# Six weight tiles multiplied unrounded, rotary rows gathered, low parts on VectorE alone, mask and dense weight in two transfers each

### Which function is being tuned?

```python
x = x + (layernorm(x) @ (weight * blocks_on(mask)).T + bias)          # 512 -> 512, 32x32 blocks
n = layernorm(x)
q, k, v = n @ Wq, ctx @ Wk, ctx @ Wv       # Wq 512x4096, Wk and Wv 512x1024; 32 heads on 8 kv heads
q, k = rotary(q, pos), rotary(k, pos)      # rows of a 512-row cos/sin table
x = x + softmax(where(mask2 == 0, -1e9, q @ k.T / sqrt(128))) @ v @ Wo                # Wo 4096x512
g = softmax over the top 2 of 4 of layernorm(x) @ Wr.T
x = x + sum_e g_e * (layernorm(x) @ A_e.T @ B_e.T) * 4
```

### What was edited?

The kernel is rewritten in these points:

- Six tiles (k0, v0, k1, v1, o0, o1) are multiplied in plain fp32; 14 are rounded. Their low parts are all made by VectorE, in halves of 1024 columns, written over the raw tile. There are 13 raw buffers instead of 6 and 5 rounded ones instead of 4. A raw buffer is free when its tile is multiplied.
- Steps on TensorE are half tiles (high, low, whole), in new order strings.
- Probabilities, values and the unrounded tiles' rows are kept in plain fp32. Softmax sums come from the exponent instruction; the score scale and the second norm's deviation are multiplied into the query's cos/sin rows, so that the second norm only subtracts the mean.
- The cos/sin rows are gathered by an indirect transfer, and identity, block and tie constants are made on the chip; the table and constant loads (394 KB) and 64 KB of positions are gone.
- Mask and dense weight come in two transfers of 512 KB each, not four of 256 KB.
- The router multiplies by the differences of its rows (16 columns) and ranks from the signs.

```diff
-TILES = tiles("k0 v0 q0 q1 q2 q3 q4 k1 q5 q6 v1 o0 q7 o1 o2 o3 o4 o5 o6 o7")
-WHOLE = tiles("k0")
-RAW_SLOTS = 6
-SPLIT_SLOTS = 4
+TILES = tiles("k0 v0 q0 q1 q2 q3 k1 q4 v1 q5 q6 q7 o0 o1 o2 o3 o4 o5 o6 o7")
+WHOLE = tiles("k0 v0 k1 v1 o0 o1")
+RAW_SLOTS = 13
+HI_SLOTS = 5
...
 PE_ORDER = """
+    warm:16 fill_blocks:0 turn_x:0 add_bias:0 warm:3 fill_blocks:1 warm:4 dense:0 dense:1 dense:2 dense:3 whole_a:k0
+    whole_b:k0 turn_x:1 whole_a:v0 whole_b:v0 turn:k0 high_a:q0 low_a:q0 high_b:q0 turn_a:0 high_a:q1 low_b:q0
...
 POOL_ORDER = """
+    make_constants:0 inverse_std:0 gather_rope:0 inverse_std:1 rope_sum:k0 rope_sum:q0 rope_sum:q1 rope_sum:q2
+    normalise:0 rope_sum:q3 rope_sum:k1 normalise:1 rope_sum:q4 normalise:2 normalise:3 rope_sum:q5 rope_sum:q6
+    normalise:4 normalise:5 rope_sum:q7 normalise:6 normalise:7 inverse_std:2
...
-            for c in range(CH):
-                sp.dma_start(w_mask[:, c, :], wmask_in[c]).then_inc(d_wmask[c], 16)
+            for h in range(2):
+                sp.dma_start(w_mask[:, 2 * h:2 * h + 2, :], wmask_in[h]).then_inc(d_wmask[h], 16)
...
+            def whole(name, tile, h):
+                wait_operands(name, tile)
+                pe.wait_ge(*loaded(tile, h))
+                left = ctxT if tile[0] in "kv" else oT[:, tile[1] % 2, :, :]
+                for i in range(2):
+                    c = 2 * h + i
+                    start, stop = flags(name, tile, i, 2)
+                    mm = pe.matmul(target(tile), left[:, c, :], raw[raw_slot(tile)][:, c, :], start=start, stop=stop)
+                finish(name, tile, mm)
...
+            def centered(_):
+
+                dve.wait_ge(turned, TURNS.index(("x", 0)) + 1)
+                dve.tensor_scalar(xn[:, :], x1[:, :], mean_var[:, 0:1], None, ALU.subtract).then_inc(ln_out, 1)
...
+            def split_lo(tile, h):
+                dve.wait_ge(hi_done, HI_COUNT.index(("hi_" + "ab"[h], tile)) + 1)
+                cols = slice(2 * h, 2 * h + 2)
+                tt(flat(w_lo[raw_slot(tile)][:, cols, :]), flat(raw[raw_slot(tile)][:, cols, :]),
+                   flat(w_hi[:, hi_slot(tile), cols, :]).bitcast(F32), ALU.subtract).then_inc(lo_done, 1)
...
+                pool.indirect_dma_start(k_rope[:, :], None, table_in, bass.IndirectOffsetOnAxis(ap=pos[:, 0:1], axis=0)
+                                        ).then_inc(d_rope, 16)
...
-            def split_lo(tile, c):
-                pool.wait_ge(hi_done, 2 * SPLIT.index(tile) + 2)
-                pool.tensor_tensor(split_chunks(w_lo, tile, c, c + 1), raw_chunks(tile, c, c + 1),
-                                   split_chunks(w_hi, tile, c, c + 1).bitcast(F32), ALU.subtract).then_inc(lo_pool, 1)
```

More of the change, by code:

```diff
@@ L113 @@
+    attended_hi:7
 """
 DVE_ORDER = """
[L115 to L123, removed]
+    stats:0 reduce_mask:0 reduce_mask:1 normalised:0 reduce_mask:2 reduce_mask:3 mask_weight:0 mask_weight:1
+    mask_weight:2 mask_weight:3 prepare_cap:0 add_dense:0 stats:1 centered:0 scale_rope:0 rope:k0 rows_lo:0 lo_a:q0
@@ new lines, with first_and_last @@
+    normalise:0 rope_sum:q3 rope_sum:k1 normalise:1 rope_sum:q4 normalise:2 normalise:3 rope_sum:q5 rope_sum:q6
+    normalise:4 normalise:5 rope_sum:q7 normalise:6 normalise:7 inverse_std:2
+"""
+PE_TILE_STEPS = ("high_a", "high_b", "low_a", "low_b", "whole_a", "whole_b", "left", "right")
+def first_and_last(order):
+    first, last = {}, {}
+    for name, arg in steps(order):
+        if name in PE_TILE_STEPS:
+            first.setdefault(arg, name)
+            last[arg] = name
+    return first, last
@@ new lines @@
+FIRST_STEP, LAST_STEP = first_and_last(PE_ORDER)
+MULTIPLIED = [arg for name, arg in steps(PE_ORDER) if LAST_STEP.get(arg) == name]
+PROJ = [arg for name, arg in steps(PE_ORDER) if FIRST_STEP.get(arg) == name and arg[0] != "o"]
+OUT_STEPS = [(name, arg) for name, arg in steps(PE_ORDER) if name in PE_TILE_STEPS and arg[0] == "o"]
+LAST_OUT = OUT_STEPS[-1][1]
+ROUNDED = [t for t in dict.fromkeys(arg for name, arg in steps(ACT_ORDER) if name in ("hi_a", "hi_b"))]
+HI_COUNT = [(name, arg) for name, arg in steps(ACT_ORDER) if name in ("hi_a", "hi_b")]
@@ L145, in shape_constants @@
+LO_COUNT = [(name, arg) for name, arg in steps(DVE_ORDER) if name in ("lo_a", "lo_b")]
+ROPE = [arg for name, arg in steps(DVE_ORDER) if name == "rope"]
+TURNS = [("x", 0), ("x", 1)] + ROPE
+VALUES = [arg for name, arg in steps(ACT_ORDER) if name == "copy_values"]
+PROB_USES = [(name, arg) for name, arg in steps(PE_ORDER) if name in ("turn_probs", "turn_a")]
+ATTENDED_LO = [arg for name, arg in steps(DVE_ORDER) if name == "attended_lo"]
+def shape_constants():
     exponent = np.arange(0, HEAD_DIM, 2, dtype=np.float32) / np.float32(HEAD_DIM)
@@ L208, in build_program @@
     kT = sb("kT", [P, KV_HEADS, TOK])
-    v_hi, v_lo = (sb(n, [P, KV_HALVES, BANK], F32R) for n in ("v_hi", "v_lo"))
+    v = sb("v_sb", [P, KV_HALVES, BANK])
+    with nc.sbuf_tensor("w_attn_sb", [P, CH, EMBED], F32) as w_attn:
+        pass
+    by_cos, by_sin = (sb(n, [P, 2, GROUP, HEAD_DIM]) for n in ("by_cos", "by_sin"))
+    raw, w_lo = [], []
+    for s in range(RAW_SLOTS):
+        with nc.sbuf_tensor(f"raw{s}", [P, CH, BANK], F32) as slot:
+            raw.append(slot)
+        w_lo.append(sb(f"w_lo{s}", [P, CH, BANK], F32R))
@@ new lines, in build_program @@
+    w_hi = sb("w_hi", [P, HI_SLOTS, CH, BANK], F32R)
+    ident, blocks = (sb(n, [P, P]) for n in ("ident", "blocks"))
+    zeros = sb("zeros", [P, P])
+    x = sb("x_sb", [P, EMBED + 1])
+    rows = x[:, 0:EMBED]
+    y = rows
+    ones = sb("ones", [1, TOK])
+    pos_f, pos_wrap = sb("pos_f", [P, 1]), sb("pos_wrap", [P, 1])
+    pos = sb("pos", [P, 1], U32)
+    k_rope, q_rope = sb("k_rope", [P, 2 * HEAD_DIM]), sb("q_rope", [P, 2 * HEAD_DIM])
+    smask = sb("smask_sb", [P, TOK], I32)
+    cap = sb("cap", [P, TOK])
@@ L218, in build_program @@
-    w_hi, w_lo = (sb(n, [P, SPLIT_SLOTS, CH, BANK], F32R) for n in ("w_hi", "w_lo"))
-    by_cos, by_sin, rot = (sb(n, [P, 2, GROUP, HEAD_DIM]) for n in ("by_cos", "by_sin", "rot"))
     qT = sb("qT", [P, 2, CORE_BATCHES, GROUP, SEQ])
-    capped = sb("capped", [P, 2, SC_W])
+    with nc.sbuf_tensor("bias_sb", [1, EMBED], F32) as bias:
+        pass
     probs = sb("probs", [P, 2, SC_W])
-    pT_hi, pT_lo = (sb(n, [P, 2, SC_W], F32R) for n in ("pT_hi", "pT_lo"))
+    pT = sb("pT", [P, 2, SC_W])
@@ L224, in build_program @@
     minus_max, row_sum, row_inv = (sb(n, [P, 2, GROUP]) for n in ("minus_max", "row_sum", "row_inv"))
-    oT_hi, oT_lo = (sb(n, [P, 2, GROUP, TOK], F32R) for n in ("oT_hi", "oT_lo"))
+    with nc.sbuf_tensor("oT", [P, 2, GROUP, TOK], F32) as oT:
+        pass
+    oT_hi = sb("oT_hi", [P, 2, GROUP, TOK], F32R)
+    oT_lo = sb("oT_lo", [P, 2, GROUP, TOK], F32R)
     stats = sb("stats", [P, 2, 6])
@@ L232, in build_program @@
     arT = sb("arT", [P, CH, ER + EXPERTS])
+    pairT = sb("pairT", [P, CH, EXPERTS, EXPERTS])
+    tie = sb("tie", [P, EXPERTS, EXPERTS])
     bT = sb("bT", [ER, EMBED])
-    logit, shifted, rank, g_exp = (sb(n, [P, EXPERTS]) for n in ("logit", "shifted", "rank", "g_exp"))
+    ahead = sb("ahead", [P, EXPERTS, EXPERTS])
+    rank, below, g_exp = (sb(n, [P, EXPERTS]) for n in ("rank", "below", "g_exp"))
     chosen = sb("chosen", [P, EXPERTS, RANK])
-    before = sb("before", [P, EXPERTS, 2, EXPERTS])
@@ new lines, in build_program @@
+    ln_stats, ln_aggr, ln_var, ln_rstd, ln_out = (sem(n) for n in ("ln_stats", "ln_aggr", "ln_var", "ln_rstd", "ln_out"))
+    blocks_reduced, blocks_filled, w_masked, attn_filled, x1_done, x1_hi, x1_lo, q_rope_set, cap_step = (sem(n) for n in (
+        "blocks_reduced", "blocks_filled", "w_masked", "attn_filled", "x1_done", "x1_hi", "x1_lo", "q_rope_set", "cap_step"))
+    a_step, pair_set = sem("a_step"), sem("pair_set")
+    hi_done, lo_done, multiplied, v_copied, rope_read, rope_added, turned, turn_read = (sem(n) for n in (
+        "hi_done", "lo_done", "multiplied", "v_copied", "rope_read", "rope_added", "turned", "turn_read"))
@@ L273, in flat @@
+    f_gates, f_gated, f_y, f_out = (sem(n) for n in ("f_gates", "f_gated", "f_y", "f_out"))
     def flat(a):
@@ L279, in loaded, with hi_slot, raw_slot, done @@
         return d_raw[n % RAW_SLOTS][h], 16 * (n // RAW_SLOTS + 1)
-    def used(tile):
-        return (wo_filled, tile[1] + 1) if tile[0] == "o" else (proj_filled, PROJ.index(tile) + 1)
-    def split_before(n, chunk):
-        by_pool = sum(t in POOL_THIRDS for t in SPLIT[:n])
-        third = SPLIT[n] in POOL_THIRDS
-        on_dve = 2 * n - by_pool + 1 + (chunk >= 2 and not third)
-        on_pool = n + by_pool + (chunk >= 2 and third) + (chunk == 3)
-        return on_dve, on_pool
-    def raw_chunks(tile, first, end):
-        return flat(raw[:, TILES.index(tile) % RAW_SLOTS, first:end, :])
-    def split_chunks(w, tile, first, end):
-        return flat(w[:, SPLIT.index(tile) % SPLIT_SLOTS, first:end, :])
+    def hi_slot(tile):
```

(210 more changed lines are left out.)

581 lines of the change are left out of this document (227 added, 354 removed).

### Where does the old version spend its time?

The page is one execution under the profiler, slowest core; times in us unless marked ns, Lnnn a source line. Parts: engine busy times, 40 slices in busy tenths (PEclk is TensorE's granted clock), DMA queues, the critical chain, the costliest instruction groups (busy, mean ns, idle before and its releaser), DMA issues.

```text
span 124.9 us, 2147 instructions; the slowest of 8 cores (122.5 to 124.9 us)
## 1 busy us (share of the span) xinstructions
PE 106.5 (85%) x528; PEld 79.8 (64%) x528; DVE 93.1 (75%) x163; ACT 63.5 (51%) x110; POOL 75.0 (60%) x55
## 2 busy tenths in 40 slices
PE   5928999998829999599974999979489999999790
PEld 5913645675528867488843778848267877779650
DVE  0349915699999999999998968999964669423442
ACT  0005200895292287499894849949564885110210
POOL 0100000189909899999999999999999394000100
PEclk9997569999999999999999599999985999999997
DMA  3899999999999999999931899895000000000002
GB/s 72 195 310 293 304 333 310 348 345 324 358 336 318 306 310 314 291 339 308 297 146 35 306 324 281 234 303 207 3 0 5 0 0 0 0 0 0 5 3 84
DMA packets 8230, 24.80 MB, mean 199 GB/s; under 512 B 917, under 2 KB 1557, under 8 KB 8218
## 3 DMA queue, kind: packets, MB, share of 16 engines
q1 hardware_dynamic: 8218, 24.67, 61.9%
HBM read 24.40 MB, written 0.26 MB: 197 GB/s over the span
## 4 chain that ended last, share of the span: by engine, by line
PE 37%; DVE 19%; issue 15%; POOL 13%; ACT 7%; DMA 5%; SPq 1%; DVEq 0%; POOLq 0%; ACTq 0%
DVE w_lo L663 9%; POOL w_lo L890 6%; PE wo_ps L388 6%; PE wo_ps L395 5%; PE wo_ps L389 5%; ACT w_hi L574 5%; DMA w_mask_sb<-w_mask 5%; PE score_ps L518 4%; POOL rot L885 4%; DVE by_sin L702 2%; PE turn_ps L373 2%; PE score_ps L434 2%; POOL probs L901 2%; PE wo_ps L500 1%; PE score_ps L512 1%
## 5 line engine op out<-in xcount | busy, mean ns | idle before, releaser
L890 POOL TENSOR_TENSOR w_lo<-raw,w_hi 128x512 fp32r<-128x512 f32 x30 | 46.8, 1581 | 3.4 <-ACT w_hi L574 3.4
L663 DVE TENSOR_TENSOR w_lo<-raw,w_hi 128x1024 fp32r<-128x1024 f32 (+1 forms) x27 | 41.7, 1569 | 0.9 <-ACT w_hi L574 0.9
L574 ACT ACTIVATE w_hi<-raw 128x1024 fp32r<-128x1024 f32 x38 | 38.5, 1054 | 2.0 <-PE wo_ps L395 2.0
L885 POOL TENSOR_TENSOR rot<-by_cos,by_sin 128x512 f32<-128x512 f32 x10 | 18.5, 1855 | 6.7 <-DVE by_sin L702 6.7
L878 POOL TENSOR_TENSOR rstd<-var_eps,minus_half 128x1 f32<-128x1 f32 x3 | 1.6, 549 | 32.2 <-DVE var_eps L668 32.2
L395 PE MATMUL proj<-w_lo,xn2T_hi 128*128 128x512 f32 x32 | 13.1, 411 | 4.2 <-POOL w_lo L890 4.1
L388 PE MATMUL proj<-w_hi,xn2T_hi 128*128 128x512 f32 x32 | 13.2, 411 | 2.8 <-ACT w_hi L574 2.8
L388 PE MATMUL wo_ps<-w_hi,oT_hi 128*128 128x512 f32 (+1 forms) x32 | 13.5, 421 | 0.0
L395 PE MATMUL wo_ps<-w_lo,oT_hi 128*128 128x512 f32 (+1 forms) x32 | 12.9, 403 | 0.0
L389 PE MATMUL wo_ps<-w_hi,oT_lo 128*128 128x512 f32 (+1 forms) x32 | 12.8, 399 | 0.0
L389 PE MATMUL proj<-w_hi,xn2T_lo 128*128 128x512 f32 x32 | 12.5, 392 | 0.0
(11 more groups left out here) (125 smaller groups left out, 186.2 us busy)
## 6 DMA issues: line engine op xcount, KB each, us to landing
raw<-wq SPq DMA_DIRECT2D x16, 512.0 KB, 14.3
raw<-wo SPq DMA_DIRECT2D x16, 512.0 KB, 6.5
raw<-wk SPq DMA_DIRECT2D x4, 512.0 KB, 11.0
raw<-wv SPq DMA_DIRECT2D x4, 512.0 KB, 11.0
w_mask_sb<-w_mask SPq DMA_DIRECT2D x4, 256.0 KB, 6.3
w_attn_sb<-w_attn SPq DMA_DIRECT2D x4, 256.0 KB, 6.6
x_sb<-x SPq DMA_DIRECT2D x1, 256.0 KB, 3.0
ctxT_sb<-ctxT SPq DMA_DIRECT2D x1, 256.0 KB, 6.9
```

Source lines behind the costliest of these rows:

```text
L574: return act.activation(dst, src, ACT.Copy)
L663: return tt(dst, value, hi.bitcast(F32), ALU.subtract)
L885: pool.tensor_tensor(rot[:, u % 2, :, :], by_cos[:, u % 2, :, :], by_sin[:, u % 2, :, :], ALU.add).then_inc(rope_added, 1)
L890: pool.tensor_tensor(split_chunks(w_lo, tile, c, c + 1), raw_chunks(tile, c, c + 1), split_chunks(w_hi, tile, c, c + 1).bitcast(F32), ALU. ...
```

### What were the times without the change?

| | |
|---|---|
| time, median of 3 | 126.87 us (125.7 to 127.2) |
| the profiled execution's span | 124.9 us (slowest core) |
| PE busy | 106.5 us (85%) |
| PE busy from 30 to 110 us, by stretches | 69.7 of 80 us |
| DVE busy | 93.1 us (75%) |
| ACT busy | 63.5 us (51%) |
| POOL busy | 75.0 us (60%) |
| DMA | 24.80 MB, mean 199 GB/s |
| granted clock, mean of the core | 0.940 |

### What was expected?

TensorE was to set the end: q0 near 27 us, 73 us of work and 5 of waits to near 105, then the 9.4 us tail: span 114.5, plus about 2: 116.5 us, 8 in 10 between 113 and 121.

### Faster or slower?

Change in run time: -5.2%.

The changed kernel took 121.14 us (median of 4, 119.34 to 121.7) against 127.02 us of the kernel before: a ratio of 0.948, 95% interval 0.937 to 0.959. The profiled execution took 119.34 us, its span is 117.4 us against 124.9.

A forecast was written before the change was run, and what follows sets the result against it.

The forecast's parts named there:

- Rounding, not matmuls, set the pace before: From 30 to 110 us: low parts nearly fill VectorE (42 us) and GpSimd (46.8 us), setting the pace.
- The engines' new loads: With all low parts on VectorE, it falls to about 75 us and GpSimd to about 30; halves take 1.1 to 1.5.
- TensorE's sum of 73 us of work and 5 of waits: From q0 to the last weight matmul: tiles, turns, scores and attention take 73 us, plus 5 us of waits.
- The dense layer ends at 18.7 us: At the start: with less data ahead, the dense layer ends at 18.7 us instead of 19.4.
- q0 starts near 27 us: At the start: k0, turn, v0 and another turn run during the second norm, so q0 starts near 27, not 29.8 us.
- Loads run ahead with thirteen buffers and end near 78 us: Weight loads: about 24.5 MB at 320 GB/s end near 78 us, before the output tiles are wanted.
- The tail of 9.4 us stays: Behind the last weight matmul: 9.4 us stays, as TensorE's fillers cover the VectorE steps the pairwise router saves.
- The way to a slower kernel: Tiles wait for VectorE at 1.6 us a half, unrounded tiles add 3 us, clock drops: near 127 us; slower 0.03.

### Why was the prediction right in its direction and 4.6 us too low?

The main cause of the gain: TensorE waits less for GpSimd. Before, GpSimd made part of the low parts of the rounded weights, and TensorE stood 4.3 us for these and 2.1 us for probabilities that GpSimd had to scale; now all low parts are made by VectorE, in less time. From the first query tile's first matmul (q0) to the last weight matmul the time fell from 85.8 to 76.6 us, and in it TensorE's idle time from 10.3 to 2.2 us. With only the second half of each tile's low part made by GpSimd again, that stretch took 84.2 us, 5.0 us of it waits for GpSimd's low parts, and the slowest core's span was 125.6 us, against 117.4 of the changed kernel and 124.9 of the kernel before. So the gain isn't had without taking GpSimd out. Whether this alone, with 19 rounded tiles and the old orders, would have given it was not tried.

- **Rounding, not matmuls, set the pace before.** Right for the idle time, by the run just named, but TensorE was busy 75.5 of the 85.8 us. And its wait of 2.8 us for a rounded part had another cause: that rounding stood on ScalarE behind the copy of a turned tile, for which ScalarE waited 2.4 us.
- **The engines' new loads:** VectorE about 75 us and GpSimd about 30 were forecast; 77.7 and 29.6 were measured. A low half of 1024 columns was put at 1.1 to 1.5 us and took 1.42.
- **TensorE's sum of 73 us of work and 5 of waits behind the start of q0.** Nearly right, 76.6 us instead of 78: TensorE was busy 74.5 us, 1.5 more than the sum of the work, and idle 2.2, 2.8 less than the waits. The two misses have opposite signs, so that the closeness of the total is in part luck.
- **The dense layer ends at 18.7 us, as less data is ahead of it.** Too late by 2.5 us: it ended near 16.2. It took 3.6 instead of 5.6 us and began 1.2 us earlier. The 2.0 us are the clock, which the forecast left out: before, TensorE stood 2.7 us for the sums of the mask's blocks and the granted clock was 0.50 from 11 to 17 us; now it stood 1.1 us and the clock stayed at 1.00. How much of the shorter wait is the two larger transfers, the constants that are no longer loaded, or the nine added fillers was not tried.
- **q0 starts near 27 us, as k0, a turn, v0 and another turn follow the dense layer while the second norm is made.** This step failed: q0 started at 31.5. The forecast summed TensorE's work and left out what VectorE's new order waits for. The step that prepares the score mask now stands ahead of the sum of x and the dense layer, and its 64 KB load was issued behind two weight tiles and landed 14.2 us after its issue, at 21.2 us. VectorE stood 7.0 us and TensorE 4.2; then v0 ran at the lower of the clock's two levels, 5.9 us in place of 3.45. With TensorE kept at work on zeros through the same gap, v0 took 3.60 us on a core that kept its full clock. In the changed kernel's own execution two cores stood only 2.4 and 2.7 us there and ran v0 at full clock, in 3.60 us: they started q0 at 27.6 and 27.9 us and spanned 114.8 and 114.4 us, near what was forecast. With the mask's step moved alone, q0 started at 25.8 us, but a second small load, the router rows behind four tiles, held TensorE 4.2 us next, and the slowest span was 117.5 us: unchanged. With both small loads issued first the kernel took 116.08 us where the changed kernel took 118.82 on the same chip.
- **Loads run ahead with thirteen buffers and end near 78 us.** Right, near 79. And they are needed: with six buffers the die medians of the span were 122.0 and 122.6 us against 116.6 and 116.7.
- **The tail of 9.4 us stays.** Right: 9.3.
- **The way to a slower kernel**, that tiles wait for VectorE's low parts at 1.6 us a half, did not come: on the slowest core none of TensorE's waits in the changed kernel names a low part of a weight, and the longest is the 4.2 us at the start.

So the span was forecast at 114.5 us and was 117.4 on the slowest core: the late q0 costs 4.5 us, and the shorter stretch and tail behind it give 1.5 back. The rest of the 4.6 us is the median of the executions, which lies 1.8 us over the profiled one, and at 121.14 us just above the forecast's range of 113 to 121. On another chip the changed kernel took 118.82 us.

### What carries over to other kernels?

When an order of steps is rewritten, go through each engine's order in the start and ask of every step what load it waits for and where that load stands in the queue: a small transfer issued behind megabytes holds everything behind its first reader. Moving one such step only uncovers the next; issuing all the small loads first took both away, at the price of a weight tile that came up to 2.1 us late. Two engines that slow each other are not two helpers: count what a share costs on both before dividing work between them. And when a result is written into its source's buffer, count how long the buffer is now taken.

### What did the runs show of the hardware?

VectorE's subtraction of two operands in SBUF and GpSimd's sum of two such operands don't run at the same time: the one that starts second takes longer by about what is left of the first. From the timeline of the kernel after:

```profile
43.53 1.21 DVE L705 TENSOR_TENSOR w_lo<-raw,w_hi 128x1024 fp32r<-128x1024 f32 x1
43.75 2.15 POOL L856 TENSOR_TENSOR by_cos<-by_cos,by_sin 128x512 f32<-128x512 f32 x1 [3.56 <-DVE by_sin L722]
...
44.67 0.68 DVE L719 TENSOR_TENSOR by_cos<-proj,q_rope 128x512 f32<-128x512 f32 x1
...
46.09 1.27 POOL L856 TENSOR_TENSOR by_cos<-by_cos,by_sin 128x512 f32<-128x512 f32 x1 [0.18 <-DVE by_sin L722]
...
46.20 2.24 DVE L705 TENSOR_TENSOR w_lo<-raw,w_hi 128x1024 fp32r<-128x1024 f32 x1
...
48.69 1.21 DVE L705 TENSOR_TENSOR w_lo<-raw,w_hi 128x1024 fp32r<-128x1024 f32 x1
```

The same 1024 columns took 1.21 us alone and 2.24 us where GpSimd's sum of 1.27 us had started first: nearly the 2.48 us of the two one after the other. Where VectorE's subtraction had started first, it kept its 1.21 us and GpSimd's sum took 2.15. VectorE's operations with one operand in PSUM kept their 0.68 us beside a busy GpSimd, as the one at 44.67 us did. The Trainium skill, "SBUF — State Buffer", section "SBUF: two separate sides", says that the port pair which the two engines share is locked for a whole instruction and the loser blocks, for a VectorE operation with two SBUF inputs against a GpSimd operation that reads SBUF. By that rule, the trace agrees.

The granted clock fell from its higher level (2.4 GHz) to the lower one (1.2 GHz) after TensorE had stood idle: 4.2 us in the changed kernel (most of v0's eight instructions 0.85 us apart, not 0.43), 4.2 us for the router rows in the run with the mask's step moved, and 5.9 us with six buffers. The Trainium skill, "TensorE: Matmul & The Clock Gate", section "HAM oscillation — how this bites in real kernels", tells of a matmul kernel whose clock falls again in its waits for loads, so that the work behind each wait is slow too. By that, the trace agrees: v0 cost 2.4 us on top of the wait. The length of the idle stretch alone doesn't tell: on two cores of the changed kernel the clock stayed at 1.00 through 2.4 and 2.7 us, and with the small loads first one core's fell to 0.50 after 2.1 us, while k0 ran. What made the difference isn't shown.
